# Short convolution of a delta rule: taps read from PSUM instead of a padded SBUF copy

**Trace summary.** The page is one execution under the profiler, slowest core; times in us unless marked ns, Lnnn a source line. Parts: engine busy times, 40 slices in busy tenths (PEclk is TensorE's granted clock), DMA queues, the critical chain, the costliest instruction groups (busy, mean ns, idle before and its releaser), DMA issues. The chain is left out here.

```text
span 3406.7 us, 45201 instructions
## 1 busy us (share of the span) xinstructions
PE 2984.4 (88%) x14908; PEld 2215.0 (65%) x14908; DVE 1921.5 (56%) x2956; ACT 1217.5 (36%) x2028; POOL 1223.8 (36%) x962
## 2 busy tenths in 40 slices
PE   6989998989989888959768768999999999999768
PEld 4548646754855574539534337888888888888665
DVE  5755765576566652222366546666666666666451
ACT  2332332323233321111122325555555555555330
POOL 2304231431333040022123346655655565554110
PEclk9999899989998998969879889999999999999979
DMA  1250043015103406758426221212222121221110
GB/s 41 68 147 8 13 121 94 14 35 153 34 20 80 135 8 281 310 198 278 166 95 183 97 105 52 76 61 79 66 75 71 61 77 61 82 67 53 38 38 11
DMA packets 256700, 311.15 MB, mean 91 GB/s; under 512 B 84560, under 2 KB 191008, under 8 KB 250672
## 3 DMA queue, kind: packets, MB, share of 16 engines
q1 hardware_dynamic: 195760, 193.44, 17.8%
q10 hardware_dynamic: 55920, 77.12, 7.1%
q0 software_dynamic: 4800, 37.63, 3.2%
HBM read 237.62 MB, written 73.29 MB: 91 GB/s over the span
## 5 line engine op out<-in xcount | busy, mean ns | idle before, releaser
L2250 POOL TENSOR_TENSOR gx_krms_sb<-gx_kmean_sb,minus_half_sb 125x4 f32<-125x4 f32 x192 | 194.0, 1010 | 437.7 <-DVE gx_kmean_sb L2297 437.6
L2118 PE MATMUL gx_ps_k<-ga_wk_sb,ga_piece_sb 128*125 128x512 f32 x1152 | 320.9, 417 | 7.6 <-PEq L1804 6.6
L2141 PE MATMUL gx_ps_s<-gx_khalf_sb,gx_qhalf_sb 128*112 128x500 f32 x1152 | 296.3, 402 | 27.8 <-issue 16.9
L2171 PE MATMUL gx_ps_o<-gx_pT_sb,gx_val_sb 125*128 125x224 f32 x1536 | 314.7, 355 | 0.1
L2311 DVE TENSOR_REDUCE gx_negmax_sb<-gx_ps_s 112x1 f32<-112x1500 f32 x128 | 220.3, 1721 | 151.7 <-PE gx_ps_s L2141 151.6
L2171 PEld LDWEIGHTS gx_ps_o<-gx_pT_sb,gx_val_sb 125*128 125x128 f32 x1536 | 280.7, 190 | 0.5 <-ACT gx_pT_sb L2197 0.5
L2141 PEld LDWEIGHTS gx_ps_s<-gx_khalf_sb,gx_qhalf_sb 128*112 128x112 f32 x1152 | 196.4, 177 | 80.9 <-issue 23.5
L2270 POOL TENSOR_TENSOR gx_khalf_sb<-gx_kT_sb,gx_khalf_sb 128x1500 fp32r<-128x1500 f32 x64 | 217.1, 3392 | 80.1 <-ACT gx_khalf_sb L2237 80.1
L2118 PEld LDWEIGHTS gx_ps_k<-ga_wk_sb,ga_piece_sb 128*125 128x125 f32 x1152 | 208.9, 191 | 47.3 <-issue 6.9
L2295 DVE TENSOR_REDUCE gx_kssq_sb<-gx_ksq_sb 125x4 f32<-125x512 f32 x192 | 131.7, 686 | 187.6 <-ACT gx_ksq_sb L2206 186.2
L475 PE MATMUL gv_psv<-gv_wv_sb,gv_vraw_sb 128*128 128x512 f32 x480 | 223.6, 612 | 14.8 <-ACT gv_vstage_sb L483 13.0
(11 more groups left out here) (326 smaller groups left out, 5854.3 us busy)
## 6 DMA issues: line engine op xcount, KB each, us to landing
gx_val_sb<-values_hbm SPq DMA_DIRECT2D x64, 768.0 KB, 4.8
values_hbm<-gv_vstage_sb ACTq DMA_DIRECT2D x120, 256.0 KB, 2.1
ca_kv_sb<-c_ctx SPq DMA_DIRECT2D x16, 1536.0 KB, 10.7
ca_kvT_sb<-c_ctxT SPq DMA_DIRECT2D x16, 1500.0 KB, 14.8
ga_raw_sb<-x_ctxT SPq DMA_DIRECT2D x48, 500.0 KB, 5.4
gv_vraw_sb<-c_pieces ACTq DMA_DIRECT2D x60, 256.0 KB, 2.8
values_hbm<-fm_vstage_sb ACTq DMA_DIRECT2D x44, 256.0 KB, 2.5
scratch_q<-gq_qT_sb SPq DMA_DIRECT2D x8, 896.0 KB, 3.6
```

Source lines behind the costliest of these rows:

```text
L2118: last = nc.tensor.matmul(ps_k[0:KT, tile % 2, :], piece[:, slot, a, c, lo:lo + KT], wk[:, b, c, :], start=((c, a, b) == terms[0]), stop=( ...
L2141: last = nc.tensor.matmul(ps_s[0:PT, b, 0:KS], qhalf[:, j, of_q, 2 * h:2 * h + 2, :], khalf[:, h // 2 % 2, of_k, b * KS:(b + 1) * KS], sta ...
L2171: last = nc.tensor.matmul(ps_o[:, 0, 0:2 * PT], val[0:KT, h // 2 % 2, x, :], pT[:, x], start=(x == 0), stop=(x == NKT - 1))
L2250: nc.gpsimd.tensor_tensor(krms[:, tile % 2], kmean[:, tile % 2], k.minus_half[0:KT, 0:4], ALU.pow)\
```

**Timings so far.**

- median of three runs: 3401.99 us (3399.2 to 3405.24)
- profiled execution: 3408.52 us, span 3406.7 us
- TensorE busy (matmul): 2984.4 us, 88%
- VectorE busy: 1921.5 us, 56%
- ScalarE busy: 1217.5 us, 36%
- GpSimd busy: 1223.8 us, 36%
- copies to the padded tile, 128: 68.7 us, 537 ns each
- granted TensorE clock, mean: 0.931

**Computes.**

```python
xp = jnp.pad(qkv, ((0, 0), (KC - 1, 0), (0, 0)))          # KC = 4
qkv_c = sum((xp[:, j:j + Tq, :] * conv_w[:, j] for j in range(KC)))
q = _l2norm(qkv_c[..., :QD].reshape(Bq, Tq, NK, DK))
k = _l2norm(qkv_c[..., QD:2 * QD].reshape(Bq, Tq, NK, DK))
v = qkv_c[..., 2 * QD:].reshape(Bq, Tq, NK, P, DV)
...
x = x + _L0_attn_ref(_layernorm(x, axis=-1), ...)
```

**Change tried.** The padded tile, its memset and ScalarE's copy go. The projection writes PSUM with sequences 64 columns apart (56 used). VectorE reads the taps from there, over both banks of a tile; a tap that looks back by `back` tokens acts on 56 - `back` columns of each sequence. TensorE now waits, ahead of each tile, until the convolution of the tile two before it is done, where it had waited for ScalarE alone.

```diff
-    raw = sb(nc, ctx, "gp_raw", [128, 4, BATCH, KC - 1 + SEQ])
+    by_seq = lambda bank: bank.rearrange("c (b t) -> c b t", t=64)[:, :, 0:SEQ]
...
-            pe.wait_ge(s.evac, 8 * n + (q - 3 if q >= 4 else 0))
+            if q % 2 == 0:
+                pe.wait_ge(s.conv_done, 4 * n + (q // 2 - 1 if h or q >= 4 else 0))
             for c in range(CC):
-                last = nc.tensor.matmul(proj[:, q % 4, 0:HALF], wt[h % 2][:, q // 2, c, :],
-                                        k.xnT[:, c, (q % 2) * HALF:(q % 2 + 1) * HALF],
+                last = nc.tensor.matmul(by_seq(proj[:, q % 4, :]), wt[h % 2][:, q // 2, c, :],
+                                        k.xnT[:, c, (q % 2) * HALF:(q % 2 + 1) * HALF]
+                                        .rearrange("c (b t) -> c b t", t=SEQ),
...
-                if h:
-                    act.wait_ge(s.conv_done, 4 * (n - 1) + tile + 1)
...
-                src = proj[:, q % 4, 0:HALF]
-                nc.scalar.copy(raw[:, tile, half * PAIRS:(half + 1) * PAIRS, KC - 1:],
-                               src.rearrange("c (b t) -> c b t", t=SEQ))
-                nc.scalar.mul(conv[:, h % 2, tile, half * HALF:(half + 1) * HALF], src,
+                nc.scalar.mul(conv[:, h % 2, tile, half * HALF:(half + 1) * HALF]
+                              .rearrange("c (b t) -> c b t", t=SEQ), by_seq(proj[:, q % 4, :]),
                               wc[h % 2][:, tile, KC - 1:KC]).then_inc(s.evac, 1)
...
+            raw = proj[:, tile % 2 * 2:tile % 2 * 2 + 2, :].rearrange("c e (b t) -> c (e b) t", t=64)
...
-                nc.vector.scalar_tensor_tensor(out=dst, in0=raw[:, tile, :, tap:tap + SEQ],
-                                               scalar=wc[h % 2][:, tile, tap:tap + 1], in1=dst,
+                back = KC - 1 - tap
+                nc.vector.scalar_tensor_tensor(out=dst[:, :, back:], in0=raw[:, :, 0:SEQ - back],
+                                               scalar=wc[h % 2][:, tile, tap:tap + 1], in1=dst[:, :, back:],
                                                op0=ALU.mult, op1=ALU.add).then_inc(done, 1)
...
-        nc.vector.memset(raw[:, :, :, 0:KC - 1], 0.0).then_inc(s.padded, 1)
-        dve.wait_ge(s.padded, grp + 1)
```

More of the change, by code:

```diff
@@ L860, in gated_delta_rule @@
         s = sems(nc, ctx, "gdn", "evac projected squared v_done ssq gm_done kq_done conv_done nsq_ready "
-                 "conv_step padded roots rnk2 lead a_out a_in a_turned solved t_in t_zero zeroed prod "
+                 "conv_step roots rnk2 lead a_out a_in a_turned solved t_in t_zero zeroed prod "
                  "wz_in wo_in v_w v_ps v_staged silu z y_ready d_ready y r r_ready w w_ready o og osq ogn ogT turned out added "
```

**After the run.** Run time went down by 0.59%.

The changed kernel takes 3383.43 us (median of 8 runs, 3377.04 to 3391.59) against 3405.42 us for the kernel before in the same rounds: ratio 0.9941, interval 0.9929 to 0.9953, so about 20 us faster (16 to 24 us by the interval). The profiled execution of after took 3377.04 us.

What follows compares the result with a forecast made beforehand. The prediction took TensorE and VectorE to bound the projection stage in turns. Its terms summed to about 1.7 us in each of four groups, near 7 us, and it forecast 3395 us, range 3381 to 3408 us.

Steps and rivals of the forecast that it cites:

- reading from PSUM ends the contention between the taps and GpSimd: Projection stage: taps with one operand in PSUM keep one duration beside GpSimd; three had taken 3.52 us undisturbed, 4.10 beside squares.
- The forecast of 13.4 us for the first head's twelve taps: First head of each group: convolution taps take 13.4 us instead of 16.43 us, about 3.35 us per tile always.
- the first head of a group would gain nothing: First head: TensorE, only two tiles ahead of the convolution, sets the end; the 2.7 us VectorE wins are used up.
- the shorter taps put 0.3 to 0.8 us per later head on the path: Three later heads: about 1 us each of contention goes, 0.3 to 0.8 us of it on the path.
- about 1.7 us in each of four groups, near 7 us: Projection stages: the summed gain over the four groups, with the last head's values also coming earlier.
- The stated way to a slower kernel, a clock drop in the first head: First head: new TensorE gaps lower its clock, about 4 us per group, giving 3411 us; chance of any slower result 0.13.
- ScalarE's copies are mostly off the path: Projection stage: of the ScalarE copy that goes, only the first tile's 0.4 us per group lies on the path.

**Why the prediction was right in direction and too small in size.**

The main cause of the gain is that VectorE's taps, the three multiply-adds per tile, are no longer held up by GpSimd's squares. With the taps still read from SBUF and only the squares cut short, the kernel took 0.9937 of the time before (0.9907 to 0.9968); the change itself took 0.9941 (0.9929 to 0.9953). In both, the twelve loops (a loop runs from one head's norms to the next head's, three in each of the four projection stages) fell from 279.6 us to 251 us.

The measured 3383.43 us lies within the forecast range of 3381 to 3408 us, but only 2 us above its lower end. The forecast gain of 7 us was about a third of the measured 20 us: the width of the range, and not its sum, took the result in.

- That reading from PSUM ends the contention between the taps and GpSimd was right. A tap took up to 2451 ns from SBUF and at most 1135 ns from PSUM. The forecast of 13.4 us for the first head's twelve taps was met (13.5 us, 16.43 us before), and 3.35 us per tile nearly so (3.41 us).
- That the first head of a group would gain nothing, because TensorE waits there for the convolution, was right. The forecast put the next head's first projection near 50.2 us instead of 49.03 us; it came at 49.96 us, and the norms reached VectorE at 56.44 us (56.33 us before). From the first projection to the start of these norms the first heads even took 1.3 us longer each (74.6 us against 69.4 us over the four groups). TensorE's new wait for the convolution is a cost: added to the old kernel by itself it made it slower, ratio 1.003 (1.0015 to 1.0045).
- That the shorter taps put 0.3 to 0.8 us per later head on the path was a little low. From norms to norms a loop took 21.95 us at full clock before and 21.04 us after, 0.9 us less: nearly all of the 1 us that the two slow tiles of a head had lost (4.10 and 3.97 us, undisturbed 3.52 us each).
- The step that failed is the size in the sum, "about 1.7 us in each of four groups, near 7 us". The projection stages gave 5.4 us per group (from 367.3 to 345.8 us). The forecast counted loops at full clock alone and had the clock only as a risk that new gaps could bring, with no term for what it could give back. But the loops before already held low-clock stretches after TensorE's waits of 1.17 to 1.34 us for the old head's values (granted clock 0.76 from 72.6 to 94 us in before, 1.00 in the changed kernel). The shorter taps bring the values earlier and the wait shrinks, and with the change or with the squares cut short no norms in the loops ran at the low clock.
- How much of the loops' 28.4 us is clock can be bounded: loops of the kernel before without the low clock, the wait filled with a repeated projection, took 263.9 us, and twelve times the 21.95 us of a loop at full clock is 263.4 us. So 12 to 16 us, from two profiles of the kernel before, were low clock, and 12.7 us (263.9 less 251.2) are shorter work. This split describes the loops, not the kernel: filling the wait alone brought no measurable gain (ratio 0.9995, 0.9981 to 1.0009). Part of what the loops gave went to the last norms of each stage, at a low clock (5.7 us over four groups), and to the first heads (1.9 us); where the rest went is not shown, and so how much of the kernel's 20 us is clock stays open.
- The stated way to a slower kernel, a clock drop in the first head, did not happen: the first head's waits of 1.18 and 0.85 us were followed by norms of 1.64 us.
- That ScalarE's copies are mostly off the path was right. With the copy kept in the changed kernel, the loops were unchanged at 251.2 us and the time was 0.9957 (0.9942 to 0.9972) of that before; the first heads took 1.3 us longer each.

**What to carry to other kernels.**

When an operation has one median and a long tail of durations, look for what else runs in the tail; here a VectorE operation with two SBUF operands met a GpSimd operation, and moving one operand to PSUM or shortening the GpSimd work removed the tail alike. If the slowed engine paces a loop with TensorE, look in the trace for low-clock stretches that follow TensorE's waits in that loop: shorter work can remove them too, but look as well for where the clock then falls instead, before counting them as gain. Freeing a copy buys little where its engine waits anyway, and a buffer held until a later reader is done can give back part of the gain at the start of each stage.

**What the runs showed of the hardware.**

- The tail of the taps needs GpSimd's large operations: with squares over 896 columns the taps reach 2451 ns, with squares over 8 columns at most 1153 ns, from the same tile. GpSimd is held up too: a square took up to 2524 ns beside the taps from SBUF and 1682 ns at most beside the taps from PSUM. The Trainium skill, SBUF — State Buffer, section "SBUF: two separate sides", says that VectorE and GpSimd share a pair of SBUF ports under an exclusive lock, which a VectorE operation with two SBUF inputs contends for only with a GpSimd operation that reads SBUF. The traces agree: with one operand in PSUM the taps show no tail (1135 ns at most).
- Waits of TensorE of 1.17 to 1.34 us ahead of sixteen one-column norms were followed by a fall to 1.2 GHz in some places and not in others, and the same place differed between two executions of the same kernel (3.01 us and 1.64 us for the second sixteen norms of the second head in the second group).
- The same matmuls with eight runs of 56 columns, 64 apart in PSUM, cost TensorE what 448 adjoining columns did: four projections took 1.77 us in both kernels at full clock.
